# A decoder layer whose first chunk projects its gate from the retained product with Wg Wi, multiplied on the chip

### What is the reference?

```python
def step(carry, xs):
    r, state = carry
    qt, kt, vt = xs                       # q: normed x; k and v: the context
    r = decay * r + kt * vt
    retained = (qt * r).reshape(B, D)
    inp = retained @ Wi.T + bi
    gate = jax.nn.sigmoid(inp @ Wg.T + bg)
    blended = gate * state + (1.0 - gate) * inp
    state = jnp.tanh(blended @ A.T + inp @ Bm.T)
    out = state @ Wo.T + bo
    return ((r, state), out)
x = x + rwkv(layernorm(x))
x = x + recurrence(layernorm(x), ctx, ctx)
x = x + feed_forward(layernorm(x))        # weights to -1, 0, 1; activations to 8 bits
```

### Which lines change?

For the first chunk alone, the gate is projected as `ret` times the matrix Wg Wi, with the bias 0.5 (Wg bi + bg), in place of `inp` times Wg. The matrix is multiplied on TensorE in fp32 (`gate_weights`), the bias there as well (`gate_bias`), both between the second chunk's keys and the first chunk's attention output, where four warm matmuls stood; ScalarE moves the matrix to SBUF ahead of its sums of the feed-forward weights, VectorE finishes the bias. Wi comes a second time, transposed (`wit`, 256 KB), and `wit`, `wg` and `wi` are loaded ahead of `a` and `bm`. The first chunk's gate now stands ahead of its input projection, each half of which goes to a bank of its own; ScalarE evicts the first half after the gate's tanh, VectorE the second half behind `recurrence_weights`. The new tiles, semaphores and the argument `wit` are declared in the parts left out.

```diff
@@ -302,6 +306,10 @@
 
             return ps[:, 0:H * s.n].rearrange("p (h n) -> p h n", h=H)
 
+        def inp_out(s, m):
+
+            return (ps_f, ps_gu[1])[m][:, 0:s.n] if s is FIRST else halves(ps_x, s)[:, m]
+
         def kvr_bank(s, i):
 
             return (ps_a, ps_f, ps_gu[0])[i] if s.c == 0 else ps_a
...
@@ -360,6 +368,9 @@
 
         def gated_inp(eng, s):
             wait(eng, s_tau, s.c + 1)
+            if s is FIRST:
+                wait(eng, s_inp_half, 1)
+                wait(eng, s_inp, 1)
             w = slice(0, s.n)
             eng.tensor_tensor(ginp[s.p][:, :, w], tau[s.p][:, :, w], inp[s.p][:, :, w], ALU.mult).then_inc(s_ginp, 1)
 
...
@@ -388,11 +399,12 @@
             load_x(CHUNKS[1])
             sp.dma_start(cin[:], ctx_d).then_inc(ld_ctx, 16)
             weight("wo", wo, wo_d)
+            weight("wit", wit, wit_d)
+            weight("wg", wg, wg_d)
+            weight("wi", wi, wi_d)
             weight("a", a32, a_d)
             weight("bm", ab, bm_d)
             sp.dma_start(bo[:], bo_d).then_inc(ld_bo, 16)
-            weight("wi", wi, wi_d)
-            weight("wg", wg, wg_d)
             for m, src in enumerate((gate_d, up_d, down_d)):
                 sp.dma_start(w_in[:, m, :], src).then_inc(ld_ffn[m], 16)
             weight("wx", wx, wx_d)
...
@@ -605,7 +617,16 @@
                     last = act.activation(ratio[s.set][:, h], dif[2][s.set][:, h], ACT.Exp, bias=nfirst[:, h:h + 1])
                 last.then_inc(s_exp, 1)
 
+            def evac_gate_weights():
+                act.wait_ge(pe_wgi, 1)
+                act.activation(wgi[:], ps_gu[1][:].rearrange("p (h n) -> p h n", h=H), ACT.Copy).then_inc(s_wgi, 1)
+
             def evac_inp(s):
+                if s is FIRST:
+                    act.wait_ge(pe_inp_half, 1)
+                    act.activation(inp[s.p][:, 0, 0:s.n], inp_out(s, 0), ACT.Identity, bias=cols[:, 5, 0:1])\
+                        .then_inc(s_inp_half, 1)
+                    return
                 wait(act, pe_inp, s.c + 1)
                 for h in range(H):
                     last = act.activation(inp[s.p][:, h, 0:s.n], halves(ps_x, s)[:, h], ACT.Identity,
...
@@ -615,9 +636,12 @@
             def evac_gate(s):
 
                 wait(act, pe_gate, s.c + 1)
+                if s is FIRST:
+                    act.wait_ge(s_bgi, 1)
+                bias = bgi if s is FIRST else bgh
                 for h in range(H):
                     last = act.activation(tau[s.p][:, h, 0:s.n], halves(ps_x, s)[:, h], ACT.Tanh,
-                                          bias=bgh[:, h:h + 1], scale=0.5)
+                                          bias=bias[:, h:h + 1], scale=0.5)
                 last.then_inc(s_tau, 1)
 
             def weight_sum(m, j):
...
@@ -685,8 +709,9 @@
                 (mix_weights_now, 0), (evac_norm, FIRST), (mix_weights_now, 1), (evac_k, FIRST),
                 (exp_decay, FIRST), (evac_v, FIRST), (exp_key, FIRST), (exp_bonus, FIRST), (denominator, FIRST),
                 (evac_norm, SECOND), (evac_r, FIRST), (one_more, FIRST), (square_ctx, FIRST),
+                (evac_gate_weights,),
             ] + [(weight_sum, *mj) for mj in SUM_START] + [
-                (evac_k, SECOND), (evac_inp, FIRST), (evac_gate, FIRST),
+                (evac_k, SECOND), (evac_gate, FIRST), (evac_inp, FIRST),
             ], pre=[
                 (-47, evac_norm), (-33, evac_k), (-30, square_ctx), (-29, exp_decay), (-28, exp_key), (-27, exp_bonus), (-26, evac_v),
                 (-21, evac_r), (-7, evac_inp), (-4, evac_gate),
...
@@ -925,6 +950,18 @@
                                   ps_x[:, 0:H * s.n].rearrange("p (h t b) -> p h t b", h=H, b=B),
                                   by_tb(rseg[s.set][:, :, :, 1:s.seg]), ALU.mult).then_inc(s_ret, 1)
 
+            def gate_bias():
+
+                dve.wait_ge(pe_bgi, 1)
+                dve.scalar_tensor_tensor(out=bgi[:], in0=ps_rec[0][:, 0:H], scalar=0.5, in1=bgh[:], op0=ALU.mult,
+                                         op1=ALU.add).then_inc(s_bgi, 1)
+
+            def evac_inp1(s):
+
+                wait(dve, pe_inp, s.c + 1)
+                dve.tensor_scalar(inp[s.p][:, 1, 0:s.n], inp_out(s, 1), cols[:, 5, 1:2], None, ALU.add)\
+                    .then_inc(s_inp, 1)
+
             def residual2(s):
                 wait(dve, pe_wx, s.c + 1)
                 wait(dve, s_x2bo, s.c + 1)
...
@@ -1029,9 +1066,9 @@
                 (mix_weights_before, 1), (retention_decay,), (stats1, SECOND), (scan_max, FIRST),
                 (difference, dve, FIRST, 0), (difference, dve, FIRST, 1), (difference, dve, FIRST, 2),
                 (norm1, dve, SECOND), (scan_q, FIRST), (bonus_q, FIRST), (scan_p, FIRST), (bonus_p, FIRST),
-                (reciprocal, FIRST, 0), (quotient, dve, FIRST), (retention, FIRST), (residual1, FIRST),
+                (reciprocal, FIRST, 0), (quotient, dve, FIRST), (retention, FIRST), (gate_bias,), (residual1, FIRST),
                 (stats2, FIRST), (norm2, dve, FIRST), (retained, FIRST), (recurrence_weights, 0),
-                (recurrence_weights, 1), (recurrence_weights, 2), (recurrence_weights, 3), (gated_inp, dve, FIRST),
+                (recurrence_weights, 1), (recurrence_weights, 2), (recurrence_weights, 3), (evac_inp1, FIRST), (gated_inp, dve, FIRST),
                 (fill, 0),
             ], pre=[
                 (-50, stats1), (-48, on_dve(norm1)), (-31, scan_max), (-28, retention), (-27, scan_q),
...
@@ -1154,21 +1191,46 @@
                 wait(pe, s_xn[1], s.c + 1)
                 transposes(ps_x, xn2[s.p], s).then_inc(pe_xn2T, 1)
 
+            def gate_weights():
+
+                pe.wait_ge(ld_w["wit"], 16)
+                pe.wait_ge(ld_w["wg"], 16)
+                for m in range(H):
+                    for k in range(H):
+                        last = pe.matmul(ps_gu[1][:, m * D:(m + 1) * D], wit[:, k, m * P:(m + 1) * P], wg[:, k, :],
+                                         start=(k == 0), stop=(k == H - 1))
+                last.then_inc(pe_wgi, 1)
+
+            def gate_bias():
+
+                pe.wait_ge(ld_small, 16)
+                for m in range(H):
+                    for k in range(H):
+                        last = pe.matmul(ps_rec[0][:, m:m + 1], wg[:, k, m * P:(m + 1) * P], cols[:, 5, k:k + 1],
+                                         start=(k == 0), stop=(k == H - 1))
+                last.then_inc(pe_bgi, 1)
+
             def inp_mm(s, m):
                 if m == 0:
                     if s.c == 0:
                         pe.wait_ge(ld_w["wi"], 16)
                     wait(pe, s_ret, s.c + 1)
-                last = project(ps_x, wi, ret[s.p], s, m)
+                for k in range(H):
+                    last = pe.matmul(inp_out(s, m), wi[:, k, m * P:(m + 1) * P], ret[s.p][:, k, 0:s.n],
+                                     start=(k == 0), stop=(k == H - 1))
                 if m == H - 1:
                     last.then_inc(pe_inp, 1)
+                elif s is FIRST:
+                    last.then_inc(pe_inp_half, 1)
 
             def gate_mm(s, m):
                 if m == 0:
                     if s.c == 0:
-                        pe.wait_ge(ld_w["wg"], 16)
-                    wait(pe, s_inp, s.c + 1)
-                last = project(ps_x, wg, inp[s.p], s, m)
+                        pe.wait_ge(s_wgi, 1)
+                        wait(pe, s_ret, s.c + 1)
+                    else:
+                        wait(pe, s_inp, s.c + 1)
+                last = project(ps_x, wgi if s is FIRST else wg, (ret if s is FIRST else inp)[s.p], s, m)
                 if m == H - 1:
                     last.then_inc(pe_gate, 1)
 
...
@@ -1179,6 +1241,8 @@
                         wait(pe, s_ginp, s.c + 1)
                     elif s.c == 0:
                         pe.wait_ge(s_prep, 1)
+                        pe.wait_ge(s_inp_half, 1)
+                        pe.wait_ge(s_inp, 1)
                     else:
                         wait(pe, s_state, CHUNKS[s.c - 1].first)
                 w, src = ((ab, inp), (an, ginp))[gated]
...
@@ -1294,9 +1358,9 @@
             run(step, start=[(norm1_T, FIRST)]
                 + all_kvr(FIRST, 0) + all_kvr(FIRST, 1) + all_kvr(FIRST, 2)
                 + [(norm1_T, SECOND), (keep_warm, 2 * WARM_N)] + all_kvr(SECOND, 0)
-                + [(keep_warm, 4 * WARM_N), (att_out, FIRST, 0), (att_out, FIRST, 1),
-                (keep_warm, 6 * WARM_N), (norm2_T, FIRST), (keep_warm, 2 * WARM_N), (inp_mm, FIRST, 0),
-                (inp_mm, FIRST, 1), (keep_warm, WARM_N), (gate_mm, FIRST, 0), (gate_mm, FIRST, 1),
+                + [(gate_weights,), (gate_bias,), (att_out, FIRST, 0), (att_out, FIRST, 1),
+                (keep_warm, 6 * WARM_N), (norm2_T, FIRST), (keep_warm, 2 * WARM_N), (gate_mm, FIRST, 0),
+                (gate_mm, FIRST, 1), (inp_mm, FIRST, 0), (inp_mm, FIRST, 1), (keep_warm, WARM_N),
                 (preactivation, FIRST, 0, 0), (preactivation, FIRST, 0, 1),
```

(15 more changed lines are left out.)

### What does the profiler show before the change?

One profiled execution on the slowest core, in us unless ns is written; L12 is line 12 of the kernel. 1 busy time (PEld: TensorE's weight loads), 2 busy tenths in 40 slices (PEclk: granted clock), 3 DMA queues, 4 the chain that ended last, 5 costly groups with the idle time before them and its releaser, 6 DMA issues.

```text
span 172.5 us, 5742 instructions; the slowest of 8 cores (170.4 to 172.5 us)
## 1 busy us (share of the span) xinstructions
PE 156.4 (91%) x2278; PEld 122.4 (71%) x2278; DVE 125.2 (73%) x525; ACT 82.0 (48%) x293; POOL 54.3 (31%) x131
## 2 busy tenths in 40 slices
PE   0398967999999998999999999999999999999793
PEld 0297736678688978887999898669976666566441
DVE  4637865789888588999987898796756377846462
ACT  2506902577277677754344753323263333165420
POOL 4152520521445649743172843030213000002100
PEclk9999999999999999999999999999999999999999
DMA  4999960000000000000000000000000000000000
GB/s 61 271 304 342 344 232 4 2 4 0 6 0 4 6 0 4 0 6 0 4 6 0 4 0 4 30 4 0 6 4 2 4 30 4 0 4 32 4 0 30
DMA packets 3339, 7.59 MB, mean 44 GB/s; under 512 B 496, under 2 KB 1648, under 8 KB 2928
## 3 DMA queue, kind: packets, MB, share of 16 engines
q1 hardware_dynamic: 3312, 7.22, 13.8%
HBM read 6.69 MB, written 0.52 MB: 42 GB/s over the span
## 4 chain that ended last, share of the span: by engine, by line
PE 74%; DVE 12%; ACT 5%; issue 3%; DMA 3%; POOL 1%; SPq 0%; DVEq 0%; ACTq 0%
PE ps_rec L1073 21%; PE ps_rec L1094 14%; PE ps_a L1136 10%; PE ps_rec L1099 9%; PE ps_x L1112 4%; PE ps_rec L1186 4%; DMA wk<-in_wk 3%; PE ps_gu L1228 3%; PE ps_x L1250 2%; PE ps_f L1118 2%; DVE gs_hi L724 2%; PE ps_f L1136 2%; PE ps_x L1118 1%; DVE st L841 1%; DVE qseg L877 1%
## 5 line engine op out<-in xcount | busy, mean ns | idle before, releaser
L1073 PE MATMUL ps_rec<-warm 128*128 128x512 f16 (+2 forms) x246 | 67.1, 347 | 0.0
L547 ACT ACTIVATE ps_ring<-ps_rec 128x8 f32<-128x8 f32 x127 | 20.6, 162 | 61.0 <-PE ps_rec L1099 57.5
L1094 PEld LDWEIGHTS ps_rec<-gs_hi,a_hi 128*128 128x128 f16 x508 | 31.7, 96 | 19.7 <-DVE gs_hi L724 15.9
L1094 PE MATMUL ps_rec<-gs_hi,a_hi 128*128 128x4 f16 x508 | 42.8, 169 | 1.6 <-DVE gs_hi L724 1.3
L1094 PE MATMUL ps_rec<-gs_hi,a_lo 128*128 128x4 f16 x508 | 41.3, 167 | 0.0
L724 DVE SCALAR_TENSOR_TENSOR gs_hi<-tau,ps_ring 128x8 f16<-128x8 f32 x127 | 21.3, 168 | 21.1 <-ACT ps_ring L547 19.5
L1094 PEld LDWEIGHTS ps_rec<-gs_hi,a_lo 128*128 128x128 f16 x508 | 32.8, 97 | 0.1
L1099 PE MATMUL ps_rec<-gs_lo,a_hi 128*128 128x4 f16 x508 | 32.7, 169 | 0.0
L728 DVE TENSOR_TENSOR_SCAN gs_lo<-ps_ring,gs_hi 128x24 f16<-128x24 f32 x127 | 26.2, 207 | 4.3
L1073 PEld LDWEIGHTS ps_rec<-warm 128*128 128x128 f16 x246 | 21.1, 96 | 8.4
L1099 PEld LDWEIGHTS ps_rec<-gs_lo,a_hi 128*128 128x128 f16 x508 | 21.2, 96 | 0.0
(11 more groups left out here) (174 smaller groups left out, 271.9 us busy)
## 6 DMA issues: line engine op xcount, KB each, us to landing
w_in<-in_gate SPq DMA_DIRECT2D x1, 1024.0 KB, 10.1
w_in<-in_up SPq DMA_DIRECT2D x1, 1024.0 KB, 12.8
w_in<-in_down SPq DMA_DIRECT2D x1, 1024.0 KB, 15.5
xin<-in_x SPq DMA_DIRECT2D x4, 128.0 KB, 10.1
cin<-in_ctx SPq DMA_DIRECT2D x1, 512.0 KB, 6.6
out<-ot SPq DMA_DIRECT2D x4, 128.0 KB, 1.7
wk<-in_wk SPq DMA_DIRECT2D x1, 256.0 KB, 4.8
wv<-in_wv SPq DMA_DIRECT2D x1, 256.0 KB, 5.0
```

The costliest lines, as they stand in the source:

```text
L547: act.activation(state, halves(ps_rec[s.p], s)[:, :, k * B:(k + 1) * B], ACT.Tanh, scale=1.0 / PRE_SCALE).then_inc(s_state, 1)
L1073: pe.matmul(spare[:, 0:w], warm[:, 0:P], warm[:, 0:w], start=not add, stop=True, skip_group_check=add)
L1094: pe.matmul(out(m), w[:, k2, m * P:(m + 1) * P], gs_hi[q][:, :, k2, 2], start=False, stop=False, skip_group_check=True)
```

### How long did it take before?

| | us |
|---|---|
| time, median of 3 runs (lowest to highest) | 174.4 (173.66 to 174.51) |
| time of the profiled execution | 174.29 |
| its span, slowest core (core 6) | 172.5 |
| spans of the 8 cores | 170.4 to 172.5 |
| PE busy | 156.4 (91%) |
| DVE busy | 125.2 (73%) |
| ACT busy | 82.0 (48%) |
| POOL busy | 54.3 (31%) |

### What was expected?

One dependent chain through TensorE, VectorE, ScalarE and GpSimd up to the first recurrence step, then 128 steps back to back. Delay 1.45 us less gain 0.55 us made 0.9 us: 175.3 us from 174.4, range 174.4 to 176.1.

### Did it help?

The edit cost 0.62% of the run time.

The changed kernel takes 175.1 us (median; 174.0 before), ratio 1.0062 with a 95% interval of 1.0047 to 1.0076: 1.1 us slower. The forecast was 175.3 us. The medians count every execution, while the ratios leave out those in a slower state, in which part of the chip ran at a lower granted clock.

What follows compares the result with a forecast made beforehand.

Steps and rivals of the forecast that it cites:

- The delay: Ahead of the first chunk's attention output on TensorE: product and bias replace four warm matmuls, about 1.45 us later.
- The product: Wg Wi on TensorE ahead of the attention output: eight instructions of 256 columns, about 1.8 us with one start-up shared.
- The bias: Bias matmuls on TensorE ahead of the attention output: eight instructions of one column, put at 0.5 us.
- The gain: Between retained product and first recurrence step: the gate no longer waits for the input projection's eviction, about 0.55 us back.
- That limit: The ungated preactivation also waits for the input's second half, evicted by VectorE after the recurrence weights; eviction about 0.3 us.
- The loads: The moved weight loads should land before their users; no time was put on them.
- The way to the other side: TensorE hides product and bias in time it waits anyway; only the 0.55 us gain stays, 173.8 us; no separate chance.

### Why was the prediction right?

**The main cause.** The kernel became slower because the products for the shortcut (Wg Wi in fp32, and the bias) stand on TensorE ahead of the first chunk's attention output, on the chain that leads to the first recurrence step. With the products alone put into the kernel before, unused, it took 175.3 us, a ratio of 1.0082, and the stretch from the second chunk's norm to the retained product grew from 7.40 to 8.97 us, as in the changed kernel. With the changed kernel's products moved behind the attention output, into the wait for norm 2, the stretch was 7.39 us again and the kernel took 173.6 us, a ratio of 0.9971. The warm matmuls that gave way cost no clock: in the profiled execution of each of these kernels the granted clock of TensorE was 0.997 to 1.000 of its 2.4 GHz on every core.

**The delay, forecast 1.45 us, measured 1.57 us.** The product was put at 1.8 us and took 1.73 us. The bias was put at 0.5 us and took 0.79 us: this is the term that was mis-sized. Less the 0.86 us of the warm matmuls these make 1.66 us; the attention output right behind them took 0.99 us in place of 1.06 us, which brings the delay to 1.59 us, close to the 1.57 us measured. So the bias alone was 0.29 us too low, and two smaller errors of 0.07 us each, in the product and in the attention output, took part of it back. I took a matmul of one column to be much cheaper than one of 128 columns. In fp32 it is not: eight instructions of one column held TensorE 0.79 us, 0.10 us each, and in the same trace four of 128 columns follow one another in 0.44 us (27.81 to 28.25 us), 0.11 us each. Both carry loads of 128x128 weights, which the changed kernel's timeline shows on their own (the bias, then the gate's projection from ret):

```profile
20.96 1.08 PEld L1209 LDWEIGHTS ps_rec<-cols,wg 128*128 128x128 f32 x8
...
26.81 0.97 PEld L1149 LDWEIGHTS ps_x<-ret,wgi 128*128 128x128 f32 x8 [0.80 <-issue]
```

Eight loads keep that path busy for about 1 us whether one column follows each or 128. That the loads set the pace is inferred from this; no run changed the loads by themselves. The Trainium skill's page "TensorE: Matmul & The Clock Gate", section "LDWEIGHTS (loading the stationary operand)", puts a load at the number of stationary columns over 1.2, in ns: 107 ns for 128. The 99 ns per instruction here agree roughly with it. The fp16 matmuls of the recurrence steps do not: there eight instructions with 128x128 weights and 4 columns took 0.21 us on the changed kernel's chain (from 34.28 us), 26 ns each, so the reading is one for fp32.

**The gain, forecast 0.55 us, measured 0.53 us.** The gate no longer waits for the input's eviction, which would save a projection and an eviction, about 1.9 us (the gate's matmuls began 1.94 us after the input's before). But the preactivation now waits for the second half of the input, which VectorE evicts behind the recurrence weights. That limit was named in the forecast, and the runs bear it out: with the last part of these weights moved behind the eviction, step 0 came 5.36 us after the start of ret's eviction in place of 5.64 us (6.17 us before the change). What then ends the wait is TensorE's projection of that half, which stands behind the gate's. With the products left out and the rest of the change kept, the gain stood alone: 5.65 us. The forecast put the end of the preactivations at 4.95 us after the retained product and called that 0.55 us sooner; its own terms add up to 4.93 us, 0.60 us sooner than the 5.53 us before. Measured were 5.01 us (26.70 to 31.71 us): the half's eviction held the chain 0.41 us with the start-up behind it, where 0.3 us was put, and the other terms were right within 0.04 us.

**The steps, not forecast, 0.16 us.** From step 0 to step 126 the changed kernel took 124.57 us, before 124.41 us. In the traces 0.11 to 0.12 us of it come in the first seven steps, where ScalarE starts one of its weight sums late without waiting for another engine (the timeline of the changed kernel, releaser in brackets):

```profile
33.71 0.16 ACT L559 ACTIVATE ps_ring<-ps_rec 128x8 f32<-128x8 f32 x1 [0.38 <-PE ps_rec L1136]
34.07 0.42 ACT L652 ACTIVATE w_abs<-w_in 128x256 f32<-128x256 f32 x1 [0.20 <-issue]
...
36.66 0.71 DVE L902 TENSOR_TENSOR_SCAN qseg<-aseg,bseg 128x264 f32<-128x264 f32 x1 [0.18 <-ACT bseg L612]
```

Before, that sum followed the tanh of step 2 by 0.07 us (32.42 and 32.49 us); here by 0.36 us. Counted from step 0, steps 3 and 4 then came 0.12 us later than before. At step 5 the two kernels were level again (5.08 us), because before the change VectorE's scan into `rseg` (0.99 us, here 0.87 us) held that step. At step 6 the 0.12 us were back: VectorE's scan into `qseg` waits for `bseg` from the late ScalarE (last line) and holds `gs_hi` behind it. The 0.15 to 0.16 us appear in the three kernels that evict the products (the matrix on ScalarE, the bias on VectorE), and not in those that leave these evictions out, wherever the products stand. Why ScalarE starts that sum late, the rows don't show; the cause stays open.

**The sum.** 1.57 - 0.53 + 0.16 = 1.20 us by the parts, 1.1 us by the ratio of the times, against the forecast 0.9 us. Two small misses, 0.12 us in the delay and 0.16 us in the steps, went the same way. That the forecast time, 175.3 us, lies only 0.2 us from the measured 175.1 us is partly luck: it was counted from 174.4 us, the median of three runs, where the kernel before took 174.0 us beside the changed one, and 0.9 us on that would be 174.9 us. The loads, left out of the forecast's sum, do cost nothing: alone they gave a ratio of 1.0003 (0.9991 to 1.0016). The weights that the products need are there in time, as the product follows the second chunk's keys at once (19.61 us); the feed-forward weights do land later, which ScalarE had time for.

**The way to the other side** was that TensorE hides the products in time it waits anyway. In the program order it had no such time ahead of the attention output: y was ready 1.85 us before that began. Behind it there were 2.5 us, in the wait for norm 2, and with the products moved there the kernel took 173.6 us. The forecast for hidden products was 173.8 us, again counted from 174.4 us.

### What carries over to other kernels?

A shortcut that needs a product prepared is judged by where the preparation stands: in front of an in-order engine's next link of the chain it costs about its length less what it replaces (here 2.52 us for 0.86 us), in a wait for another engine that is as long (here 2.5 us) it costs nothing, and the chain of waits shows both places. When a path is shortened, look for the next engine in line before counting the gain; here the second half's projection and VectorE's list left 0.53 of 1.94 us. An fp32 matmul with one column cost nearly as much here as one with 128 (0.10 and 0.11 us an instruction); the loads of the weights are the same.

### What was not expected of the hardware?

- Eight fp32 instructions with one column each held TensorE 0.79 us, against about 0.9 us for eight of 128 columns.
- In the kernels that evict the products, where ScalarE's list held the eviction of the matrix, one weight sum in step 2 began 0.36 us after the tanh before it in place of 0.07 us, with no engine to wait for, and step 6 came 0.12 us later for it, on each of the 8 cores.
